# Eight-stage gated transformer on one core: gating of all batches at once, values in column groups, norms made batch by batch

**Profiler page.** The page is one execution under the profiler, slowest core; times in us unless marked ns, Lnnn a source line. Parts: engine busy times, 40 slices in busy tenths (PEclk is TensorE's granted clock), DMA queues, the critical chain, the costliest instruction groups (busy, mean ns, idle before and its releaser), DMA issues. The chain is left out here.

```text
span 1685.6 us, 26597 instructions
## 1 busy us (share of the span) xinstructions
PE 1444.7 (86%) x8875; PEld 891.3 (53%) x8875; DVE 1021.8 (61%) x1652; ACT 356.8 (21%) x705; POOL 62.8 (4%) x100
## 2 busy tenths in 40 slices
PE   2989758999999966997999999999787789996575
PEld 1666623444444435665667777666443656652232
DVE  6577569778871137233566667666334256767886
ACT  1333321111113012101112121211111223332221
POOL 2000020000000000000000000000004000000000
PEclk9999858999999988898999999999698899998887
DMA  5000011011100037000000000000120000000000
GB/s 208 2 0 0 1 38 38 20 38 37 33 0 1 0 98 171 0 0 6 27 22 18 21 26 26 20 26 21 66 40 1 1 1 1 0 0 1 12 19 19
DMA packets 52311, 44.56 MB, mean 26 GB/s; under 512 B 38497, under 2 KB 38689, under 8 KB 51362
## 3 DMA queue, kind: packets, MB, share of 16 engines
q1 hardware_dynamic: 52258, 43.85, 8.8%
HBM read 41.74 MB, written 2.10 MB: 26 GB/s over the span
## 5 line engine op out<-in xcount | busy, mean ns | idle before, releaser
L932 DVE TENSOR_SCALAR f_side<-f_chunk 128x1536 f16<-128x1536 f32 x165 | 148.1, 955 | 46.1 <-PE f_sum L776 45.0
L776 PE MATMUL f_sum<-f_side,f_diag 128*128 128x512 f16 x495 | 122.2, 389 | 9.6 <-DVE f_side L932 8.1
L776 PEld LDWEIGHTS f_sum<-f_side,f_diag 128*128 128x128 f16 x495 | 47.9, 100 | 92.0 <-issue 45.0
L1573 PE MATMUL a_ps_b<-h_all,weights_a 128*128 (+1 forms) x768 | 92.1, 280 | 1.3 <-PEq L124 1.3
L1573 PEld LDWEIGHTS a_ps_b<-h_all,weights_a 128*128 128x128 f32 x768 | 89.1, 195 | 5.9 <-issue 5.9
L1661 PE MATMUL a_ps_y<-weights_a,a_o_t 128*128 128x512 f32 x192 | 89.3, 613 | 2.7 <-DVE a_v_ones L1793 2.0
L795 PE MATMUL f_gate<-h_all,f_w_t 128*128 128x512 f32 (+1 forms) x176 | 87.6, 598 | 0.0
L795 PE MATMUL f_up<-h_all,f_w_t 128*128 128x512 f32 (+1 forms) x176 | 79.6, 592 | 0.0
L847 PE MATMUL f_sum<-weights_a 128*128 128x512 f32 (+1 forms) x176 | 75.7, 592 | 0.0
L453 PE MATMUL a_o<-weights_a 128*128 128x128 f32 x512 | 70.1, 287 | 0.0
L453 PEld LDWEIGHTS a_o<-weights_a 128*128 128x128 f32 x512 | 62.7, 196 | 7.4 <-issue 3.5
(11 more groups left out here) (334 smaller groups left out, 2677.1 us busy)
## 6 DMA issues: line engine op xcount, KB each, us to landing
f_chunk<-in_l_w SPq DMA_DIRECT2D x30, 256.0 KB, 3.0
weights_a<-in_l_wgu SPq DMA_DIRECT2D x16, 232.0 KB
weights_a<-in_l_wq SPq DMA_DIRECT2D x48, 64.0 KB, 2.4
weights_a<-in_l_wo SPq DMA_DIRECT2D x1, 3072.0 KB, 11.6
weights_a<-in_l_wd SPq DMA_DIRECT2D x16, 192.0 KB, 3.1
x_res<-in_x SPq DMA_DIRECT2D x1, 2048.0 KB, 8.1
ctx_nat<-in_ctx SPq DMA_DIRECT2D x1, 2048.0 KB, 11.2
a_mask<-in_mask SPq DMA_DIRECT2D x1, 2048.0 KB, 15.7
```

The lines of the kernel that those rows point to most:

```text
L776: mm = nc.tensor.matmul(psum[:, j, :], diag[:, k, :], side[:, k % RING, j * D:(j + 1) * D], start=(k == 0), stop=(k == LEVELS - 1), skip_g ...
L932: nc.vector.tensor_scalar(side[:, k % RING, :], wch[:, u, :], bounds[k], steps[k][0], ALU.is_le if k < ZERO else ALU.is_gt, ALU.mult).then ...
L1573: mm = nc.tensor.matmul(pb[:, u % 2, g * P:(g + 1) * P], wq_of(k, u, g), h_t[:, k, bass.ds(b * P, P)], start=(k == 0), stop=(k == KT - 1))
```

**Timings so far.**

- median of three executions: 1694.49 us (1693.63 to 1696.26)
- the profiled execution: 1687.38 us, its span 1685.6 us
- TensorE busy: 1444.7 us, 86% of the span
- VectorE busy: 1021.8 us, 61%
- ScalarE busy: 356.8 us, 21%
- GpSimd busy: 62.8 us, 4%
- mean granted TensorE clock: 0.92 of 2.4 GHz

**Task.**

```
x = x + tanh(g_xattn[i]) * attention_i(layernorm(x), ctx)
x = x + tanh(g_ffn[i])   * ffn_i(layernorm(x))            # i = 0 .. 3
```

```
# layer 1, ffn: low-rank experts, mixed by one set of weights per batch
q      = mean_over_positions(x) @ Wq.T
coeffs = softmax(q @ keys.T / sqrt(128))                  # one per batch and expert (8)
out    = x @ W_org.T + einsum(coeffs, x @ lora_down) @ lora_up
# layer 2, attention: 16 query heads of 96 columns on 4 key heads, keys from [context, x]
out    = softmax(q k.T / sqrt(96)) v,  then  out @ Wo.T
# layer 2, ffn: base product with a bias, plus the best two of 8 small experts
out    = x @ W_base.T + b_base + experts(x)
```

**Modification.**

1. A class `NextNorm` makes the norm of the next stage batch by batch, behind each update. It is used in `l0_ffn` (for `l1_attention`) and in `l1_ffn` (for `l2_attention`); the two `layernorm_all` blocks are gone. The loads of the weights of `l1_ffn` move into the SP list of `l0_ffn`, behind the transposes of `w3`.
2. `l1_ffn` is written anew: the low-rank products run over four batches (512 columns), the query, the scores and the coefficients are made for all batches at once, and the loops are written out.
3. `l2_attention` makes the weighted values in column groups, already transposed: the values are the stationary operand (32 columns for each key head, in four column groups) and 512 columns of probabilities move. The denominators are products with ones. The 12 transposes and their three copies are gone; VectorE takes a reciprocal of 512 columns and scales three times 512. `wo` is loaded in 16 parts, with its rows in the new order. The order of the lists of TensorE and VectorE changes.
4. `l2_ffn` adds the bias on VectorE: it is loaded into all 128 partitions, scaled by the gate once, and added to `x` before the update.

The core of the diff:

```diff
+class NextNorm:
+    def meanvar(self, dve, b):
+        dve.wait_ge(self.chip.ln_sems["stats_ready"], self.base + b + 1)
+        nc.vector.bn_aggr(mv[:, b, :], self.chip.ln_stats[:, b, :]).then_inc(self.s_mv, 1)
+        dve.wait_ge(self.s_mv, 2 * b + 1)
+        nc.vector.tensor_scalar(mv[:, b, 1:2], mv[:, b, 1:2], EPS, None, ALU.add).then_inc(self.s_mv, 1)
+    def rstd(self, pool, b):
+        pool.wait_ge(self.s_mv, 2 * b + 2)
+        chip.nc.gpsimd.tensor_tensor(chip.ln_rstd[:, b:b + 1], chip.ln_mv[:, b, 1:2], chip.ln_mhalf[:, 0:1], ALU.pow)\
+    def normalized(self, dve, b, out):
+        dve.wait_ge(self.s_rstd, b + 1)
+        chip.nc.vector.tensor_scalar(out, chip.x[:, b, :], chip.ln_mv[:, b, 0:1], chip.ln_rstd[:, b:b + 1], ...
 l0_ffn:
+                sp.wait_ge(s_w3t, MT)
+                for dst, src, landed in l1_ffn_loads(chip):
+                    sp.dma_start(dst, src).then_inc(landed, 16)
                     row_stats(chip, dve, b, s_x, b + 1)
+                    norm.meanvar(dve, b)
+                    norm.normalized(dve, b, chip.hall[:, b * D:(b + 1) * D])
 l2_attention_loads:
-    return loads + [(wv, a["l2_wv"], landed), (wo, a["l2_wo"], landed)]
+    loads.append((wv, a["l2_wv"], landed))
+    for r in range(KV2):
+        for m in range(4):
+            to = wo[32 * r:32 * r + 32, :, :].rearrange("p (n m) o -> p m n o", m=4)
+            loads.append((to[:, m], a["l2_wo"][32 * m:32 * m + 32, U2 * r:U2 * r + U2, :], landed))
 l1_attention:
-    layernorm_all(chip, "a1", transposed=False, loads=l1_ffn_loads(chip))
 l1_ffn (TensorE):
+                def downs(part, tiles):
+                    ...
+                            mm = nc.tensor.matmul(phl[:, t, :], down[:, k, t * P:(t + 1) * P],
+                                                  h_t[:, k, part * D:(part + 1) * D], start=(k == 0), stop=(k == KT - 1))
+                downs(0, (0, 1))
+                queries()
+                downs(0, (2,))
+                scores()
+                downs(0, (3,))
+                for b in range(NB):
+                    if b == HALF:
+                        downs(1, range(KT))
+                    outputs(b)
+                    if b:
+                        transposed(b - 1)
+                transposed(NB - 1)
 l1_ffn (VectorE):
+                nc.vector.tensor_reduce(hm[:, :, :], h_t.rearrange("p k (b t) -> p k b t", b=NB), AX.X, ALU.add)\
+                ...
+                def updated(b):
+                    ...
+                    row_stats(chip, dve, b, s_x, b + 1)
+                    norm.meanvar(dve, b)
+                    if b >= 2:
+                        dve.wait_ge(s_tn, b - 1)
+                    norm.normalized(dve, b, hn[:, b % 2, :])
+                for part in range(2):
+                    for b in range(part * HALF, part * HALF + HALF):
+                        scaled(b)
+                    for b in range(part * HALF, part * HALF + HALF):
+                        updated(b)
 l2_attention:
-        layernorm_all(chip, "a2", transposed=True, prepare=constants,
-                      scratch=o[:, 0:2 * D].rearrange("p (u n) -> p u n", u=2))
+                def weighted_values(b, first=False):
+                    after(pe, s_v, b * 2 + 2)
+                    after(pe, s_pt, b * 8 + 8)
                     if not first:
+                        after(pe, s_rec, b)
+                    for out, of in [(po, lambda part, r: ones32[:, :])] + \
+                            [(pst[:, u, :], lambda part, r, u=u: v[:, part, r, 32 * u:32 * u + 32]) for u in range(U)]:
+                        for part, p in enumerate((pt0, pt1)):
+                            for r in range(KV2):
+                                mm = nc.tensor.matmul(out[row(r), :], of(part, r), p[:, r, :], start=(part == 0),
+                                                      stop=(part == 1), skip_group_check=True)
+                        mm.then_inc(s_pv, 1)
 l2_attention, cycle (TensorE):
-                        output(b - 1, range(6, OT))
+                        output(b - 1, range(8, OT))
                     scores_t(b, 1)
...
+                    queries(n, 0, (s_kt, b * 3 + 2))
+                    weighted_values(b, first)
                     queries(n, 1)
+                    values(n, 0, None if first else (s_x, b))
                     queries(n, 2, (s_qt, b * 3 + 4))
                     keys(n, 0, (s_qt, b * 3 + 5))
                     keys(n, 1, (s_qt, b * 3 + 6))
                     keys(n, 2, (s_kt, b * 3 + 4))
                     values(n, 1, (s_v, b * 2 + 3))
+                    scores(n, 0, (s_ot, b * 3 + 3))
+                    output(b, range(0, 3), (s_v, b * 2 + 4))
                     scores(n, 1)
+                    output(b, range(3, 6))
+                    maxima_as_rows(n, (s_kt, b * 3 + 6))
+                    output(b, range(6, 8))
 l2_attention, cycle (VectorE), behind the first two parts of rounding(b, 2):
+                    reciprocals(b)
+                    for u in range(U):
+                        normalized(b, u)
...
+                    nc.vector.reciprocal(rec[:, :], po[:, :]).then_inc(s_rec, 1)
+                    nc.vector.tensor_tensor(ot[:, u, :], pst[:, u, :], rec[:, :], ALU.mult).then_inc(s_ot, 1)
 l2_ffn:
+            (bias, chip.args["l2_bias"].rearrange("a n -> (a n)").partition_broadcast(P), chip.s_l2f)]
-                        nc.tensor.matmul(pout[:, u, :], ones[:, :], bias, start=False, stop=False)
+                        nc.vector.tensor_tensor(chip.x_at(b), chip.x_at(b), bias, ALU.add).then_inc(s_xb, 1)
```

More of the change, by code:

```diff
@@ L1273, in _ @@
                 nc.gpsimd.memset(ones[:], 1.0).then_inc(s_c, 1)
-                with pool.Fori(0, NB // 2) as pair:
-                    for u in range(2):
-                        b = pair * 2 + u
-                        after(pool, s_y, b + 1)
-                        nc.gpsimd.tensor_copy(hs[:, u, :, :], h_t[:, :, bass.ds(b * P, P)]).then_inc(s_hs, 1)
+                for b in range(NB):
+                    norm.rstd(pool, b)
             @block.tensor
@@ new lines, in _ @@
+                pe.wait_ge(s_c, 1)
+                def downs(part, tiles):
+                    if part and tiles[0] == 0:
+                        pe.wait_ge(s_hl, HALF)
+                    for t in tiles:
+                        for k in range(KT):
+                            mm = nc.tensor.matmul(phl[:, t, :], down[:, k, t * P:(t + 1) * P],
+                                                  h_t[:, k, part * D:(part + 1) * D], start=(k == 0), stop=(k == KT - 1))
+                        mm.then_inc(s_hp, 1)
@@ new lines, in queries, with scores @@
+                def queries():
+                    pe.wait_ge(s_hm, 1)
+                    for k in range(KT):
+                        mm = nc.tensor.matmul(pq, wq[:, k, :], hm[:, k, :], start=(k == 0), stop=(k == KT - 1))
+                    mm.then_inc(s_q, 1)
+                def scores():
+                    pe.wait_ge(s_qk, 1)
+                    nc.tensor.matmul(pscore, ones[:], qk[:, :, :].rearrange("p b e -> p (b e)"), start=True, stop=True)\
+                      .then_inc(s_sc, 1)
@@ new lines, in outputs @@
+                def outputs(b):
+                    if b >= 2:
+                        pe.wait_ge(s_x, b - 1)
+                    for k in range(KT):
+                        nc.tensor.matmul(pout[:, b % 2, :], h_t[:, k, b * P:(b + 1) * P], worg[:, k, :],
+                                         start=(k == 0), stop=False)
+                    pe.wait_ge(s_hl, b + 1)
+                    for t in range(KT):
+                        mm = nc.tensor.matmul(pout[:, b % 2, :], hl[:, b % HALF, t, :], up[:, t, :], start=False,
+                                              stop=(t == KT - 1))
+                    mm.then_inc(s_y, 1)
@@ new lines, in _, with transposed @@
+                downs(0, (0, 1))
[3 more added lines that the diff above has]
+                downs(0, (3,))
+                def transposed(b):
+                    pe.wait_ge(norm.s_h, b + 1)
+                    if b:
+                        pe.wait_ge(s_hn, b)
+                    for k in range(KT):
+                        mm = nc.tensor.transpose(ptn[:, k * P:(k + 1) * P], hn[:, b % 2, k * P:(k + 1) * P], chip.ident[:])
+                    mm.then_inc(s_tn, 1)
@@ L1313, in _ @@
+                for b in range(NB):
+                    if b == HALF:
+                        downs(1, range(KT))
+                    outputs(b)
+                    if b:
+                        transposed(b - 1)
+                transposed(NB - 1)
             @block.scalar
             def _(act):
-                with act.Fori(0, NB // 2) as pair:
-                    for u in range(2):
-                        b = pair * 2 + u
-                        after(act, s_nmx, b + 1)
-                        nc.scalar.activation(e8[:, u, :], psc[:, u, 0:E1], ACT.Exp, bias=nmx[:, u, :],
```

(15 more changed lines are left out.)

298 lines of the change are left out of this document (124 added, 174 removed).

**Effect.** New time over old: 0.9684, so faster.

The changed kernel takes 1639.91 us (median of three executions, 1638.06 to 1645.64), the ratio to the kernel before is 0.9684 (95% interval 0.9644 to 0.9723). The profiled execution took 1638.06 us with a span of 1636.3; 1641 was predicted as a median, and 1634.0 for a profiled execution.

What follows compares the result with a forecast made beforehand. TensorE was taken as the bound, busy 48.37 of 48.70 us in l2_attention's cycle. Gains 5.9 + 17.7 + 9.5 + 13.5 + 6.8 = 53.4 off 1687.38 gave 1634.0, plus 7.1 a median of 1641 us; range 1630 to 1661.

Steps and rivals of the forecast that it cites:

- the 7.1 us: Whole kernel: the profiled execution of 1687.38 us lay 7.1 below the median of 1694.49, so 7.1 was added at the end.
- A: Join of l0_ffn and l1_attention: only the last batch's norm chain is left, 8.7 us become 2.8, gain 5.9.
- B: l1_ffn with l2_attention's norm: 112.2 us to the first query become 95.3, TensorE starts 0.8 earlier, gain 17.7.
- C, the cycle: l2_attention's cycle, seven times: 12 transposes go, weighted values cost the same, gain 1.35 each, 9.5 us in all.
- I charge 0.1 per cycle: l2_attention's cycle: cost of the change of product form, set against 1.46 us of transposes saved.
- C, the last cycle: l2_attention's last cycle, without cover: 45.2 us become 30.0 to 32.6, gain taken as 13.5.
- D: l2_ffn: 6.3 us from bias products gone, 1.5 at the end, 1.0 lost to the larger bias load, gain 6.8.
- the 1.4 worked out from the rule: l2_ffn: by the SBUF exclusion rule VectorE's additions would lengthen GpSimd's query layout by 1.4 us, giving 1642.
- (a): Rival, l2_attention's cycle: VectorE becomes the bound through the late 3.36 us reciprocal; 3.15 us a cycle gives 1663, chance 0.10.
- (b): Rival, the joins: overlap fails, l1_ffn's norm chain holds outputs (1656) or wo's loads end l1_attention (1647), chance 0.10.
- (c): Rival, l2_attention's weighted values: column groups run one after another, 27.5 us instead of 7.04 per batch, 1805, chance 0.04.
- (d): Rival, all changed stretches: gains half as large all round, from unseen waits, 1668 us, chance 0.03.

Runs made afterwards that it cites:

- undo_norm_l1: Changed kernel, but the norm of l1_attention is again a block of its own carrying the l1_ffn loads; 1644.39 us, ratio 0.9745.
- norm_block_l2: Changed kernel, but the norm of l2_attention is again a block behind l1_ffn, gating of all batches at once kept; 1649.28 us, ratio 0.9769.
- out_pieces: Changed kernel, but l2_attention's output products per cycle are cut 3, 4, 2, 3 instead of 3, 3, 2, 4; 1641.35 us, ratio 0.9720.
- undo_groups: Changed kernel with the l2_attention of before, its norm still made behind l1_ffn's updates; 1660.18 us, ratio 0.9839.
- bias_row: Changed kernel, but l2_ffn's bias is loaded as one 2 KB row, spread by a TensorE product and scaled into SBUF; 1637.34 us, ratio 0.9694.
- undo_bias: Changed kernel with the l2_ffn of before, bias as a product on TensorE and one row loaded; 1649.55 us, ratio 0.9776.
- bias_psum: Changed kernel, but l2_ffn's bias is loaded as one row, spread by TensorE, and the scaled bias stays in PSUM; 1641.56 us, ratio 0.9698.
- two_reciprocals: Changed kernel with a second, unread 128x512 reciprocal on VectorE in every cycle of l2_attention; 1649.81 us, ratio 0.9758.
- one_group: Changed kernel, but 24 of 32 weighted-value products per batch go to the first column group, part of the result left out; one execution, 1769.47 us.
- best: Changed kernel with l3_attention loads in l2_ffn's main block, scaled bias in PSUM, output cut 3, 4, 2, 3; 1638.50 us, ratio 0.9683.

**Why the prediction was right.**

1641 was forecast and 1639.91 measured, and the sum over the changed stretches was 52.4 where 53.4 stood. That the median came within 1.1 us is in part luck. For the profiled execution 1634.0 was forecast and 1638.06 measured; the 7.1 us added for the way from the profile to the median were 1.9 in the changed kernel, which hides the 3.1 us lost in stretches outside the sum. Part by part:

- **A** (5.9, measured 6.1): right, shown by undo_norm_l1. The one-batch chain of the earlier trace rows was the right price, 2.6 us with the meeting where 2.8 stood. SP's 77 loads ended at 661.6 us, before the stage did.
- **B** (17.7, measured 19.1): right. The low clock at the start (0.82) cost 8.41 - 6.9 = 1.5 us, as charged. The terms that were mis-sized are the transposes, six times 0.43 = 2.6 us among the products where 3.4 stood for seven, and the tail after the last output, 772.83 - 766.77 = 6.1 where 6.7 stood. norm_block_l2 adds what the sum didn't tell apart: the larger part of the 18.5 us, 11 to 12, is the gating's, for the most part small products made once instead of batch by batch and only 1.5 us of waits; the norm's share is 6 to 7.5.
- **C, the cycle** (9.5, measured 6.7): the mechanism was right, the weighted values cost what the earlier trace rows said and the transposes are gone. The step that failed is "I charge 0.1 per cycle" for all that stands against the 1.46: it is 1.46 - 1.07 = 0.39. Of that 0.23 is a wait that the prediction didn't look for, the maxima behind three output products: they have 2.57 us there for 2.36 of reduction and two hand-overs; out_pieces gives 0.23 back. The other 0.16 no run took apart. The rows show 0.09 us on entering the form (862.62 - 858.85 = 3.77 for the queries that took 985.75 - 982.07 = 3.68 at this place before) and 0.11 on leaving it (the last set takes 0.97 for 0.86), where one change was charged, but the second lies within the 7.0 us of the weighted values; and the output is cut into four pieces, not three. Another 0.5 of the 2.8 us that part C fell short lies ahead of the first cycle, where the first 96 records of the queries took 13.24 us instead of 12.58.
- **C, the last cycle** (13.5, measured 14.8): right against the execution that was profiled, for a reason that is only partly the change. The prediction read the clock of 0.50 in the earlier trace rows as the price of the old order; undo_groups has the same order at 1.00 and takes 39.2 us. The order is worth 8.8 us. That the whole term came out is luck: one profile had the low clock in this cycle and the other did not.
- **D** (6.8, measured 5.8): the pair gained 2.4 instead of 2.1, since the 0.3 around the bias product went with it; the end gained 1.0 instead of 1.5, as GpSimd's layout took 14.95 us instead of 14.46. The mis-sized term is the bias load, taken as 1.0 and 2.6 in truth (bias_row gives back 2.3, undo_bias 2.1). The nearest row for it was not the 0.51 us of an issue but the 6.87 us that the full queue held a later load, `wv`.

By the rule of the Trainium skill on changes of tiling mode (TensorEngine Tiling (Array Packing), Key Properties) TensorE drains at each. The trace agrees as far as it goes, with a delay at either change, the 0.09 and the 0.11 us above; the drain itself is not in the rows. By the rule of the Trainium skill on VectorE and GpSimd (SBUF — State Buffer, SBUF: two separate sides) the additions and GpSimd's passes hold each other up. The trace agrees, as bias_psum shows; the price was 0.5 us at the end of `l2_ffn`, not the 1.4 worked out from the rule.

The rivals: (a) VectorE as the bound of the cycle is refuted by two_reciprocals, which adds more than its 3.15 us and leaves the cycle alone. (b) No output of `l1_ffn` waits for a norm chain, and `wo`'s loads did not end `l1_attention`. (c) fell to the column groups running abreast; its price is what one_group shows, 3.43 us instead of 0.86 for eight records. (d) The gains were not half as large: the stretches sum to 52.4.

**What to carry to other kernels.**

Price a new operation from the stage of the same program that has its form already: the column groups and the reciprocal came out to a few hundredths of a microsecond, the one-batch norm chain to 0.2. When a stretch without cover shows a low clock, sum it at both levels, since another execution of the same order may be granted the other one. Read the queue that ends a block before making one of its loads larger, and ask of each load in it whether it could be issued in the next block.

**What was not expected of the hardware.**

- The order of products over the four column groups within a set of eight matters little (7.07 us against 7.00), though all on one group takes four times as long.
- In one execution TensorE stood still for 3.74 us, the clock fell meanwhile (mean 0.81, then 0.80 behind it), and the 24 records behind it cost another 2.7 us (13.22 against 10.54 us). The same order of the old last cycle was granted 0.50 in one execution and 1.00 in another, and the new last cycle had 2 us at 0.50 in norm_block_l2, out_pieces and best, and none in the changed kernel, with the same wait of 2.18 us ahead of its weighted values.
- Spreading one row of 2 KB over 128 partitions by its load held a later issue, that of `wv`, by 1.1 to 1.8 us more (8.32 to 8.68 us in eight profiles against 6.87 to 7.23 in four with the row alone).
